# Edge-scored mixture tail of a small vision tower: expert outputs fetched at the end of the count, gates in fewer steps, the many-chunks branch at the end

## The chip, the cores and the metric

One Trainium2 chip, one core. The kernel is written engine by engine: TensorE (PE), VectorE (DVE), ScalarE (ACT), GpSimd (POOL) and SyncE (SP, which here only issues transfers) each run a program of their own and meet at semaphores. The metric is the device time of one execution in microseconds (us), lower is better; the median of three runs before the change is 694.86 us.

## What is computed

64 images of 96x96 become 65 tokens of width 64 each (a two-level wavelet transform, resized and multiplied by a small matrix, plus a class token): 4160 nodes. A four-layer state-space block follows, with a layer normalisation each. The last part, which the change touches, is a graph attention that yields gates for four experts:

```python
h = (x_flat @ W_gat).reshape(M, HEADS, NUM_EXPERTS)
e = leaky_relu(a_src[src] + a_dst[dst])             # 262144 edges + self loops
ee = exp(e - e_max[dst]);  denom = segment_sum(ee, dst)
agg = segment_sum(h[src] * alpha[:, :, None], dst).reshape(M, HEADS * NUM_EXPERTS) + b_gat
scores = _layernorm(agg, ln_gamma, ln_beta).reshape(M, HEADS, NUM_EXPERTS).mean(1)
topk_s, topk_i = top_k(scores, 2);  w = softmax(topk_s)
for ei in range(4):
    g = where(topk_i == ei, w, 0.0).sum(-1)
    out = out + g[..., None] * (gelu(x @ W1[ei] + b1[ei]) @ W2[ei] + b2[ei])
```

Indices beyond the last node are clipped to it, so most edges that are drawn end at the last node. They are counted per source (a histogram); the others are sorted by destination and scanned.

## The kernel before

**Layout.** Nodes lie in 128 partitions of 33 slots. In the tail each step is done for the upper 20 slots (`UP`, slots 13 to 32) and then for the lower 13 (`LOW`).

**Edges.** POOL scatters the live edges into lists by destination (`scatter_block`, line 782), fetches each partition's list, and then gathers the source rows of its edges, one indirect transfer for each of up to 192 columns (`gather_column`, line 720): the first 128 always (`first_in` counts them), then groups of four as far as the data need them (`chunk_pool`, lines 733 to 736; 36 more columns here). It waits until these have landed, signals `gath_in` (line 741), passes a branch and a drain (lines 744 and 746) and gathers the scan results at the ends of the segments (`gather_end`, line 763): 20 for the upper slots out of the first stored table, then 13 for the lower slots out of both.

**The count.** Meanwhile DVE spreads the class codes of 256 columns at a time into `spread` (`count_last_dve`, lines 458 and 460) and PE multiplies them into `bank7` (`count_last_pe`, line 467), in eight groups; `h_used` counts the groups that PE has done. `spread` shares its memory with `ye`, the four experts' outputs, so nothing may be loaded into `ye` before PE's last group.

**Experts.** PE, ACT and SP compute the experts tile by tile between the groups of the count and store each tile to DRAM (`ye_tab`, lines 541 and 545), 33 tiles beside the count and three more after it.

**After the count, DVE** scans the first 128 columns (`scan_scores`, `scan_sums`), copies the count out of PSUM (line 1713, `hsum`), waits for its way through DRAM into node order (`lastc`), sets up the self loops and the last node's share (`graph_start`), adds the bias to three experts' outputs (`add_bias`, line 1067), scans the remaining columns, adds the fourth bias, and then for `UP` and `LOW` in turn merges the gathered scan results (`chunk_merge`), computes the gates (`graph_end`) and weighs the experts (`combine`). Between the merge and the gates of `LOW` stands a branch, `v.If(n > 1)` at line 1733, around a large block for data with more than 192 edges in a partition; n is 1 here, so the block is jumped over.

**SP's queue after the count**, in program order: the first 128 scan columns (line 1403, behind `scan_ok`), the count to DRAM and back (lines 1406 and 1408, with a wait for the first between them), three experts' outputs into `ye` (line 1413), the last expert tiles, the remaining scan columns (line 1418), the fourth expert (line 1421), and the two result parts.

**Normalisation.** Each `layer_norm` (seven of them, beside POOL's scatter) and each `graph_end` scales the sum of squares and adds epsilon on DVE (lines 700 and 1311) before ACT takes the root.

## Time and profile before

| what | us |
|---|---|
| runs | 693.48, 694.86, 696.0 (median 694.86) |
| profiled execution, whole | 694.68 |
| its span, first to last instruction | 692.8 |
| busy: DVE / POOL / PE / ACT | 531.6 / 427.5 / 364.8 / 129.0 |

The profile is one execution. Its page gives busy time by engine, the chain of work that ended last, and groups of instructions; the trace behind it can be asked for instructions in order of time (the timeline), for the records of one source line, and for who waited for whom. In a timeline an engine's name with a q (SPq, POOLq) is its sequencer, which may be a dozen instructions ahead of the engine. Text in brackets at the end of a row is the idle time of the engine before it and what ended it; "issue" is idle time for which the profile shows no other engine or transfer. All times are in us from the start of the span.

### The profile page before, as it was taken

To read this page: it belongs to the slowest core of one execution; us is meant where nothing else is said; L and a number is where in the kernel's file an instruction comes from. 1 tells how busy PE (TensorE), PEld (TensorE's weight loads), DVE (VectorE), ACT (ScalarE), POOL (GpSimd) and SP (SyncE) were. 2 spreads that over 40 slices of the span, in tenths; PEclk is the share of its full clock that TensorE was granted. 3 is DMA by queue.
4 is the path that set the end of the run, shared out by engine and by line. 5 is a ranking of instruction groups with operands and counts; after the bars stand their busy time and mean duration, and the time that the engine had idled before them with its cause. 6 is when DMAs were issued, how large, how long until landed. Compare 5 with 4: busy or idle time off the path is not lost.

```text
span 692.8 us, 10335 instructions
## 1 busy us (share of the span) xinstructions
PE 364.8 (53%) x3377; PEld 306.5 (44%) x3377; DVE 531.6 (77%) x1734; ACT 129.0 (19%) x244; POOL 427.5 (62%) x389
## 2 busy tenths in 40 slices
PE   0769946756156160795979159689698620000000
PEld 0743445756146160795776057659496520000000
DVE  4997887979999989995527899987975282563877
ACT  0111100242424333130203002020203030000312
POOL 1297300477878777777754777777768777367400
PEclk9995557568576675796989669797889855555555
DMA  9500000000000000000442212221202129731010
GB/s 258 140 1 0 0 1 0 3 2 2 1 2 1 1 3 1 2 3 2 90 118 38 36 11 30 31 33 20 41 10 42 10 27 206 89 93 39 7 38 24
DMA packets 49904, 25.31 MB, mean 37 GB/s; under 512 B 43454, under 2 KB 47503, under 8 KB 48699
## 3 DMA queue, kind: packets, MB, share of 16 engines
q1 hardware_dynamic: 36586, 21.80, 12.5%
q0 software_dynamic: 11520, 2.62, 6.3%
q10 hardware_dynamic: 1744, 0.25, 0.3%
q8 instruction: 25, 0.41, 0.3%
q14 instruction: 29, 0.23, 0.1%
HBM read 14.07 MB, written 10.42 MB: 35 GB/s over the span
## 4 chain that ended last, share of the span: by engine, by line
POOL 35%; issue 24%; DVE 21%; DMA 10%; DVEq 6%; PE 1%; SPq 1%; POOLq 1%; ACT 0%; ACTq 0%
POOL late L720 19%; POOL edge_list L782 14%; DMA spread_room<-ye_tab 3%; DMA edge_list<-ring_k,ring_i 2%; DVE oh L944 2%; DVE key L858 2%; DMA ring_k<-tabs 2%; DVE tabs L910 2%; POOL key L763 2%; DVEq L913 1%; DVE key L854 1%; DVE spread_room L1081 1%; DMA late<-in_edge_index 1%; DVEq L1254 1%; DVE tabs L1244 1%
## 5 line engine op out<-in xcount | busy, mean ns | idle before, releaser
L720 POOL DMA_INDIRECT late<-node_tab,srci x164 | 172.0, 1049 | 61.6 <-issue 61.6
L782 POOL DMA_INDIRECT edge_list<-ring_k,ring_i x144 | 157.9, 1096 | 45.3 <-issue 43.5
L467 PE MATMUL bank<-spread_room 128*65 128x64 bf16 x2048 | 129.3, 243 | 57.6 <-DVEq L461 57.6
L467 PEld LDWEIGHTS bank<-spread_room 128*65 128x65 bf16 x2048 | 128.2, 160 | 58.7 <-DVEq L461 58.7
L458 DVE TENSOR_SCALAR spread_room<-hcode 128x512 bf16<-128x512 bf16 x512 | 115.0, 304 | 26.9 <-PE bank L467 26.3
L562 PE MATMUL wide<-eye,u 128*128 128x128 f32 x112 | 23.8, 401 | 81.8 <-DVE u L705 76.4
L562 PEld LDWEIGHTS wide<-eye,u 128*128 128x128 f32 x112 | 21.4, 215 | 82.7 <-DVE u L705 70.7
L529 ACT ACTIVATE oh<-wide,b1c 128x512 f32<-128x512 f32 (+1 forms) x36 | 23.4, 652 | 173.6 <-PE wide L481 173.5
L782 POOL DMA_INDIRECT edge_list<-tabs x16 | 17.7, 1107 | 58.5 <-DVE tabs L994 53.9
L490 PEld LDWEIGHTS wide<-w,oh 128*128 128x128 f32 x264 | 33.9, 200 | 34.7 <-issue 20.7
L991 DVE SCALAR_TENSOR_TENSOR spread_room<-iota,late 128x128 bf16<-128x128 f32 x160 | 44.4, 346 | 0.0
L490 PE MATMUL wide<-w,oh 128*128 128x64 f32 x264 | 38.8, 291 | 10.5 <-ACT oh L529 10.5
L481 PE MATMUL wide<-uT,w 64*128 64x512 f32 (+1 forms) x72 | 37.1, 610 | 0.0
L1216 DVE COPY_PREDICATED late<-tabs,bank 128x768 f32<-128x768 uint16 x33 | 33.9, 1028 | 2.5
L763 POOL DMA_INDIRECT key<-scan_tab,upperi x20 | 21.1, 1053 | 18.3 <-issue 18.3
L1557 PE MATMUL wide<-waver,spread_room 96*96 96x32 f32 x128 | 20.7, 347 | 20.9 <-DMA pick<-c_pick 20.9
L1557 PEld LDWEIGHTS wide<-waver,spread_room 96*96 96x96 f32 x128 | 20.6, 280 | 20.9 <-DMA pick<-c_pick 20.9
L1571 PE MATMUL wide<-spread_room 32*128 32x512 f32 x32 | 26.9, 1031 | 1.1 <-ACT spread_room L1456 1.1
L578 PE MATMUL wide<-wlin,uT 128*128 128x128 f32 x192 | 25.9, 284 | 0.0
L578 PEld LDWEIGHTS wide<-wlin,uT 128*128 128x128 f32 x192 | 23.4, 196 | 0.3
L553 ACT ACTIVATE sq<-xc 128x1024 f32<-128x1024 f32 (+1 forms) x14 | 15.1, 1082 | 42.4 <-DVE xc L694 41.4
L944 DVE TENSOR_TENSOR oh<-tabs,iota_b 128x2048 bf16<-128x2048 bf16 x10 | 22.1, 2283 | 0.5 <-issue 0.5
(312 smaller groups left out, 674.9 us busy)
## 6 DMA issues: line engine op xcount, KB each, us to landing
spread_room<-ye_tab SPq DMA_DIRECT2D x4, 1056.0 KB, 11.8
ye_tab<-oh SPq DMA_DIRECT2D x64, 64.0 KB
late<-node_tab,srci POOLq DMA_INDIRECT x164, 2.4
spread_room<-in_x SPq DMA_DIRECT2D x4, 576.0 KB, 10.1
edge_list<-ring_k,ring_i POOLq DMA_INDIRECT x144
late<-in_edge_index SPq DMA_DIRECT2D x2, 1024.0 KB, 6.2
scan_tab<-late SPq DMA_DIRECT2D x1, 1536.0 KB, 6.0
edge_list<-spread_room SPq DMA_DIRECT2D x4, 264.5 KB, 4.2
```

Source lines behind the costliest of these rows:

```text
L458: v.tensor_scalar(spread_hl[:, d], codes, float(d), None, ALU.is_equal)
L467: m = pe.matmul(bank7[0:DHI, 0:DLO], run[:, 0:DHI], run[:, DHI:DHI + DLO], start=(g == 0 and j == 0), stop=(g == H_GROUPS - 1 and j == HCO ...
L481: pe.matmul(wide[:, (k % 2) * 512:(k % 2) * 512 + n], w1[lo:lo + 64, e, :], rhs, start=True, stop=True).then_inc(hid_mm, 1)
L490: last = pe.matmul(wide[:, (2 + b) * 512 + H * r4:(2 + b) * 512 + H * r4 + H], hidT[:, b, P * r4:P * r4 + P], w2[:, e, :], start=True, sto ...
L562: last = (pe.transpose(wide[:, 128 * i:128 * i + 128], u[:, 2 * i:2 * i + 2, :], eye[:, :]) if i < 16 else pe.transpose(wide[0:64, 2048:20 ...
L578: return pe.matmul(wide[:, 128 * i:128 * i + 128], uT[:, i, :], wlin[:, w, :], start=True, stop=True)
L720: pool.indirect_dma_start(gath[:, l, :], None, node_tab, bass.IndirectOffsetOnAxis(ap=srci[:, l:l + 1], axis=0)).then_inc(signal, 16)
L763: pool.indirect_dma_start(seg[:, k, :], None, table, bass.IndirectOffsetOnAxis(ap=index, axis=0))\
L782: pool.indirect_dma_start(edge_list, bass.IndirectOffsetOnAxis(ap=places, axis=0), keys, None, bounds_check=LIST_ROWS * ROW - 1, oob_is_er ...
L944: v.tensor_tensor(oh[:, q % 2, :, :], bc(cls_tab[:, bass.ds(i * BIG + q * BLK, BLK)], P), mid(iota_b[:, :], BLK), ALU.is_equal).then_inc(o ...
L991: v.scalar_tensor_tensor(unused[:, j, :], iota[:, 0:P], cls[:, j:j + 1], base[:, :], ALU.is_equal, ALU.mult, accum_out=ranks[:, j:j + 1])
L1557: last = pe.matmul(wide[0:SIDE, (i % 4) * 512 + 32 * k:(i % 4) * 512 + 32 * k + 32], xs[:, 4 * i + k, :], waver[:, :], start=True, stop=True)
```

## The change

The three experts' outputs are fetched into `ye` as soon as PE has finished the count (`sp.wait_ge(h_used, H_GROUPS)`), ahead of everything else in SP's queue; the count is copied out of PSUM by ACT instead of DVE, and its way through DRAM follows the expert loads and stands before the first scan columns. The fourth expert is fetched once the last tile is stored, before SP waits for the second scan. In `chunk_merge` the mask of slots without edges is made once, in `chunk_places` (`absent`), and two products with it are dropped. In `graph_end` the mean is subtracted in one fused step, ACT scales and adds epsilon inside its root, gamma and beta are folded (`score_constants`) so that the normalisation is applied to four scores instead of 16 values, and the ranking takes six comparisons in place of twelve and four fills. `LOW` is finished before the branch for more chunks, on every engine; a second ending for all slots (`AGAIN`) overwrites the result if the branch is taken. The diff, cut to its core:

```diff
-        PART_OF = [slice(UPPER, SLOTS), slice(UPPER, SLOTS), slice(0, UPPER)]
+        PART_OF = [slice(UPPER, SLOTS), slice(0, UPPER), slice(0, SLOTS)]
...
-            act.activation(s3[:, :], s2[:, :], ACT.Sqrt).then_inc(rt_ok, 1)
+            act.activation(s3[:, :], s2[:, :], ACT.Sqrt, bias=eps[:, 0:1], scale=1.0 / H).then_inc(rt_ok, 1)
...
-            v.tensor_scalar(s2[:, :], s2[:, :], 1.0 / H, EPS, ALU.mult, ALU.add).then_inc(var_ok, 1)
+            v.drain().then_inc(var_ok, 1)
...
+            v.tensor_scalar(absent, bc(has[:, :], HEADS), -1.0, 1.0e30, ALU.add, ALU.mult)
...
         def chunk_merge(v, at, done):
 
-            hb, mc, old, new, dn = (n4[:, k, at] for k in range(5))
+            mc, cand, old, new, dn = (n4[:, k, at] for k in range(5))
             old_sum, new_sum, got = n16[:, 0, at], n16[:, 1, at], seg[:, at]
             top_, den, num = st[:, at, MX], st[:, at, DN], st[:, at, NM]
-            v.tensor_copy(hb, bc(has[:, at], HEADS))
-            v.drain()
-            v.tensor_scalar(mc, hb, -1.0, 1.0e30, ALU.add, ALU.mult)
-            v.drain()
-            v.tensor_tensor(mc, mc, got[:, :, MX], ALU.add)
-            v.drain()
-            v.tensor_tensor(mc, mc, top_, ALU.max)
+            v.tensor_tensor(cand, got[:, :, MX], absent[:, at], ALU.add)
+            v.drain()
+            v.tensor_tensor(mc, cand, top_, ALU.max)
             v.drain()
             v.tensor_tensor(old, top_, mc, ALU.subtract)
-            v.tensor_tensor(new, got[:, :, MX], mc, ALU.subtract)
-            v.drain()
-            v.tensor_scalar(new, new, 0.0, None, ALU.min)
+            v.tensor_tensor(new, cand, mc, ALU.subtract)
+            v.drain()
+            v.tensor_scalar(new, new, -1.0e4, None, ALU.max)
+            v.drain().then_inc(a_req, 1)
             v.tensor_copy(top_, mc)
-            v.drain().then_inc(a_req, 1)
             v.wait_ge(a_done, done)
-            v.tensor_tensor(new, new, hb, ALU.mult)
-            v.drain()
...
+        def score_constants(v):
+
+            v.tensor_scalar(gamr[:, 1:3, :], gamr[:, 1:3, :], 1.0 / HEADS, None, ALU.mult)
+            v.drain()
+            v.reduce_sum(betar[:, :], gamr[:, 2, :].rearrange("p (a b) -> p b a", a=HEADS), axis=X)
+            v.drain()
+
         def graph_end(v, i):
 
             at = PART_OF[i]
             n = at.stop - at.start
-            inv, agg, x2 = n4[:, 0, at], n16[:, 0, at], n16[:, 1, at]
+            inv, ex, sc, loss = (n4[:, k, at] for k in range(4))
+            cen, x2 = n16[:, 0, at], n16[:, 1, at]
             mean, var = s1[:, at], s2[:, at]
             v.tensor_scalar(inv, st[:, at, DN], 1e-16, None, ALU.add)
             v.drain()
             v.reciprocal(inv, inv)
             v.drain()
-            v.tensor_tensor(heads(agg), heads(st[:, at, NM]), bc4(inv), ALU.mult)
-            v.drain()
-            v.tensor_tensor(agg, agg, mid(gamr[:, 0, :], n), ALU.add)
-            v.drain()
-            v.reduce_sum(mean, agg, axis=X)
-            v.drain()
-            v.tensor_scalar(mean, mean, 1.0 / HE, None, ALU.mult)
-            v.drain()
-            v.tensor_tensor(agg, agg, bc(mean, HE), ALU.subtract)
-            v.drain()
-            v.tensor_tensor(x2, agg, agg, ALU.mult)
+            v.tensor_tensor(heads(cen), heads(st[:, at, NM]), bc4(inv), ALU.mult)
+            v.drain()
+            v.tensor_tensor(cen, cen, mid(gamr[:, 0, :], n), ALU.add)
+            v.drain()
+            v.reduce_sum(mean, cen, axis=X)
+            v.drain()
+            v.scalar_tensor_tensor(cen, bc(mean, HE), -1.0 / HE, cen, ALU.mult, ALU.add)
+            v.drain()
+            v.tensor_tensor(x2, cen, cen, ALU.mult)
             v.drain()
             v.reduce_sum(var, x2, axis=X)
-            v.drain()
-            v.tensor_scalar(var, var, 1.0 / HE, EPS, ALU.mult, ALU.add).then_inc(fin_var[i], 1)
+            v.drain().then_inc(fin_var[i], 1)
+            v.tensor_tensor(x2, cen, mid(gamr[:, 1, :], n), ALU.mult)
+            v.drain()
+            v.reduce_sum(sc, x2.rearrange("p s (a b) -> p s b a", a=HEADS), axis=X)
             v.wait_ge(fin_root[i], 1)
             v.reciprocal(mean, s3[:, at])
             v.drain()
-            v.tensor_tensor(agg, agg, bc(mean, HE), ALU.mult)
-            v.drain()
-            v.tensor_tensor(agg, agg, mid(gamr[:, 1, :], n), ALU.mult)
-            v.drain()
-            v.tensor_tensor(agg, agg, mid(gamr[:, 2, :], n), ALU.add)
-            v.drain()
-            sc, ex, sel = n4[:, 0, at], n4[:, 1, at], n4[:, 2, at]
-            v.reduce_sum(sc, agg.rearrange("p s (a b) -> p s b a", a=HEADS), axis=X)
-            v.drain()
-            v.tensor_scalar(sc, sc, 1.0 / HEADS, None, ALU.mult)
-            v.drain()
-
-            for e in range(EXPERTS):
-                for o in range(EXPERTS):
-                    if o != e:
-                        v.tensor_tensor(n4[:, 3 + e, at, o], sc[:, :, o], sc[:, :, e],
-                                        ALU.is_ge if o < e else ALU.is_gt)
-                    else:
-                        v.memset(n4[:, 3 + e, at, o], 0.0)
-            v.drain()
-            for e in range(EXPERTS):
-                v.reduce_sum(sel[:, :, e], n4[:, 3 + e, at], axis=X)
+            v.tensor_tensor(sc, sc, bc(mean, EXPERTS), ALU.mult)
+            v.drain()
+            v.tensor_tensor(sc, sc, mid(betar[:, :], n), ALU.add)
+            v.drain()
             v.reduce_max(mean, sc, axis=X)
-            v.drain()
-            v.tensor_scalar(sel, sel, 1.5, None, ALU.is_lt)
+            v.memset(x2[:, :, 0:HE:EXPERTS + 1], 0.0)
+            v.drain()
             v.tensor_tensor(ex, sc, bc(mean, EXPERTS), ALU.subtract)
             v.drain().then_inc(fin_req[i], 1)
+
+            for k in range(1, EXPERTS):
+                n_k, step = EXPERTS - k, EXPERTS + 1
+                early_, late_ = sc[:, :, 0:n_k], sc[:, :, k:EXPERTS]
+                v.tensor_tensor(x2[:, :, EXPERTS * k:EXPERTS * k + step * (n_k - 1) + 1:step], early_, late_, ALU.is_ge)
+                v.tensor_tensor(x2[:, :, k:k + step * (n_k - 1) + 1:step], late_, early_, ALU.is_gt)
+            v.drain()
+            v.reduce_sum(loss, x2.rearrange("p s (e o) -> p s e o", o=EXPERTS), axis=X)
+            v.drain()
             v.wait_ge(fin_exp[i], 1)
-            v.tensor_tensor(ex, ex, sel, ALU.mult)
+            v.scalar_tensor_tensor(ex, loss, 1.5, ex, ALU.is_lt, ALU.mult)
             v.drain()
             v.reduce_sum(mean, ex, axis=X)
...
+            ye_rows = ye_tab.rearrange("e (p s) h -> p e s h", s=SLOTS)
+            sp.wait_ge(ye_st, stored_by(9 * (EXPERTS - 1)))
+            sp.wait_ge(h_used, H_GROUPS)
+            for e in range(EXPERTS - 1):
+                sp.dma_start(ye[:, e], ye_rows[:, e]).then_inc(ye_in[0], 16)
+
+            sp.wait_ge(hsum_ok, 1)
+            sp.dma_start(last_tab[0:NODES].rearrange("(a b) -> a b", b=DLO), hsum[:, :]).then_inc(hsum_st, 16)
+            sp.wait_ge(hsum_st, 32)
+            sp.dma_start(lastc[:, :], last_tab.rearrange("(p s) -> p s", s=SLOTS)).then_inc(hsum_in, 16)
+
             first_rows = first_tab.rearrange("(p l) f -> p l f", l=LEAST_COLS)
             rest_rows = rest_tab.rearrange("(p l) f -> p l f", l=CW - LEAST_COLS)
             sp.wait_ge(scan_ok, 1)
             sp.dma_start(first_rows, scans[:, 0:LEAST_COLS, :]).then_inc(first_st, 16)
-
-            sp.wait_ge(hsum_ok, 1)
-            sp.dma_start(last_tab[0:NODES].rearrange("(a b) -> a b", b=DLO), hsum[:, :]).then_inc(hsum_st, 16)
-            sp.wait_ge(hsum_st, 32)
-            sp.dma_start(lastc[:, :], last_tab.rearrange("(p s) -> p s", s=SLOTS)).then_inc(hsum_in, 16)
-
-            ye_rows = ye_tab.rearrange("e (p s) h -> p e s h", s=SLOTS)
-            sp.wait_ge(ye_st, stored_by(9 * (EXPERTS - 1)))
-            for e in range(EXPERTS - 1):
-                sp.dma_start(ye[:, e], ye_rows[:, e]).then_inc(ye_in[0], 16)
             for k in range(sum(TILES) - 1, 9 * EXPERTS):
                 expert_store(sp, k)
+            sp.wait_ge(ye_st, stored_by(9 * EXPERTS))
+            sp.dma_start(ye[:, EXPERTS - 1], ye_rows[:, EXPERTS - 1]).then_inc(ye_in[1], 16)
 
             sp.wait_ge(scan_ok, 2)
             sp.dma_start(rest_rows, scans[:, LEAST_COLS:, :]).then_inc(scan_st, 16)
-
-            sp.wait_ge(ye_st, stored_by(9 * EXPERTS))
-            sp.dma_start(ye[:, EXPERTS - 1], ye_rows[:, EXPERTS - 1]).then_inc(ye_in[1], 16)
 
             sp.wait_ge(chunk_ok, 1)
             n = nc.sync.value_load(ctl[0:1, 1:2], min_val=1, max_val=MAX_CHUNKS)
             sp.wait_ge(fin_out[UP], 1)
             store_nodes(sp, UP, d_out)
+            sp.wait_ge(fin_out[LOW], 1)
+            store_nodes(sp, LOW, d_out)
...
+            act.wait_ge(h_used, H_GROUPS)
+            act.activation(hsum[:, :], bank7[0:DHI, 0:DLO], ACT.Copy).then_inc(hsum_ok, 1)
...
-            v.wait_ge(h_used, H_GROUPS)
-            v.tensor_copy(hsum[:, :], bank7[0:DHI, 0:DLO])
-            v.drain().then_inc(hsum_ok, 1)
             graph_start(v)
+            score_constants(v)
...
             chunk_merge(v, PART_OF[LOW], 5)
+            graph_end(v, LOW)
+            combine(v, LOW)
             with v.If(n > 1):
...
-                v.wait_ge(upper_stored, 1)
+                v.wait_ge(first_done, 1)
                 graph_end(v, AGAIN)
                 combine(v, AGAIN)
-            graph_end(v, LOW)
-            combine(v, LOW)
```

## Rows read from the trace of the kernel before

**Rows 1.** The page, part 4: the chain that ended last, by engine.

```profile
POOL 35%; issue 24%; DVE 21%; DMA 10%; DVEq 6%; PE 1%; SPq 1%; POOLq 1%; ACT 0%; ACTq 0%
```

**Rows 2.** POOL timeline: start, length, engine, line, operation, operands [idle before].

```profile
518.53 11.81 POOL L720 DMA_INDIRECT late<-node_tab,srci  x1 [3.88 <-issue]
...
594.55 0.94 POOL L720 DMA_INDIRECT late<-node_tab,srci  x1 [0.30 <-issue]
...
608.00 1.00 POOL L763 DMA_INDIRECT key<-scan_tab,upperi  x1 [12.50 <-issue]
...
626.10 2.50 POOL L763 DMA_INDIRECT key<-scan_tab,upperi  x1 [0.30 <-issue]
...
633.91 0.94 POOL L763 DMA_INDIRECT key<-scan_tab,upperi  x1 [0.31 <-issue]
```

**Rows 3.** Records of line 746, POOL's sequencer: length in ns, then first and last start.

```profile
L746 POOLq DRAIN  x1: 4242/4242/4242, 603.0 to 603.0; - x1
```

**Rows 4.** PE timeline, last group of the count (x: instructions merged in the row).

```profile
529.60 16.16 PE L467 MATMUL bank<-spread_room 128*65 128x64 bf16 x256 [2.85 <-DVEq L461]
```

**Rows 5.** SP timeline, same columns: transfers issued after the count.

```profile
570.22 0.45 SPq L1406 DMA_DIRECT2D last_tab<-hsum  x1
...
576.33 3.56 SPq L1413 DMA_DIRECT2D spread_room<-ye_tab  x3
...
579.99 25.88 SPq L545 DMA_DIRECT2D ye_tab<-oh  x6
...
618.92 0.43 SPq L1421 DMA_DIRECT2D spread_room<-ye_tab  x1
...
690.01 0.26 SPq L420 DMA_DIRECT2D out_h<-spread_room  x1
```

**Rows 6.** DVE timeline from the last group of the count to the first merge.

```profile
516.36 13.03 DVE L458 TENSOR_SCALAR spread_room<-hcode 128x512 bf16<-128x512 bf16 x64 [4.11 <-PE bank L467]
...
583.13 0.30 DVE L1036 TENSOR_TENSOR u<-xc 128x132 f32<-128x132 f32 x1 [12.99 <-DMA u<-last_tab]
...
598.06 6.89 DVE L1067 TENSOR_TENSOR spread_room<-spread_room,b2r 128x2112 f32<-128x2112 f32 x3 [7.13 <-DMA spread_room<-ye_tab]
...
625.41 2.36 DVE L1067 TENSOR_TENSOR spread_room<-spread_room,b2r 128x2112 f32<-128x2112 f32 x1 [6.92 <-DMA spread_room<-ye_tab]
...
636.25 0.20 DVE L1261 COPY u<-has 128x80 f32<-128x80 f32 x1 [8.48 <-DMA key<-scan_tab,upperi]
```

**Rows 7.** POOL timeline, one scatter column beside DVE.

```profile
175.84 1.94 POOL L782 DMA_INDIRECT edge_list<-ring_k,ring_i  x1 [0.30 <-issue]
```

**Rows 8.** DVE timeline at the same moment: two additions back to back.

```profile
175.70 2.43 DVE L1662 TENSOR_TENSOR u<-u,sq 128x1024 f32<-128x1024 f32 x2
```

**Rows 9.** DVE timeline of the tail: gates of UP, merge and gates of LOW.

```profile
640.97 0.20 DVE L1293 TENSOR_SCALAR u<-xc 128x80 f32<-128x80 f32 x1
...
646.44 0.49 DVE L1315 TENSOR_TENSOR sq<-sq,s 128x320 f32<-128x320 f32 x1
...
647.01 0.49 DVE L1317 TENSOR_TENSOR sq<-sq,gamr 128x320 f32<-128x320 f32 x1
...
649.24 0.20 DVE L1330 TENSOR_TENSOR u<-u 128x20 f32<-128x20 f32 x1
...
654.01 4.29 DVE L1074 TENSOR_TENSOR spread_room<-spread_room,u 128x1280 f32<-128x1280 f32 x3
...
664.66 0.21 DVE L1261 COPY u<-has 128x52 f32<-128x52 f32 x1
...
671.59 0.21 DVE L1293 TENSOR_SCALAR u<-xc 128x52 f32<-128x52 f32 x1 [2.94 <-issue]
...
682.30 2.90 DVE L1074 TENSOR_TENSOR spread_room<-spread_room,u 128x832 f32<-128x832 f32 x3
```

**Rows 10.** Records of line 700, the scaling in each layer normalisation.

```profile
L700 DVE TENSOR_SCALAR s<-s x7: 182/183/184, 146.0 to 301.5; 128x33 f32<-128x33 f32 x7
```

**Rows 11.** DVE timeline, first step on the fetched edge lists.

```profile
364.20 0.32 DVE L1118 TENSOR_SCALAR key<-iota,ecnt 128x192 f32<-128x192 f32 x1 [12.83 <-POOLq L717]
```

More of the change, by code:

```diff
@@ L59 @@
 DHI, DLO = 65, 64
-ENDINGS = ["upper", "upper_again", "lower"]
-UP, AGAIN, LOW = 0, 1, 2
+ENDINGS = ["upper", "lower", "again"]
+UP, LOW, AGAIN = 0, 1, 2
 CODES = 2 * DHI
@@ L241, in tower @@
         n4, gates = u_room(P, 8, SLOTS, HEADS), u_room(P, SLOTS, EXPERTS)
+        absent = n4[:, 7]
         lastc = u_room(P, SLOTS)
@@ L272, in tower @@
         gamr = sb("gamr", [P, 3, HE])
+        betar = sb("betar", [P, EXPERTS])
+        eps = sb("eps", [P, 1])
         w1 = sb("w1", [P, EXPERTS, HID])
@@ L365, in tower @@
         res_in = sem("residual_loaded")
-        upper_stored = sem("upper_output_stored")
-        again_out = sem("upper_output_stored_again")
+        first_done = sem("first_result_stored")
+        again_out = sem("output_stored_again")
         fin_var = [sem(f"{w}_variance_ready") for w in ENDINGS]
@@ L1088, in finish_act @@
             act.wait_ge(fin_var[i], 1)
-            act.activation(s3[:, at], s2[:, at], ACT.Sqrt).then_inc(fin_root[i], 1)
+            act.activation(s3[:, at], s2[:, at], ACT.Sqrt, bias=eps[:, 0:1], scale=1.0 / HE).then_inc(fin_root[i], 1)
             act.wait_ge(fin_req[i], 1)
@@ L1314, in graph_end @@
             v.drain()
[L1315 removed]
+            v.tensor_tensor(sc, sc, bc(mean, EXPERTS), ALU.mult)
             v.drain()
[L1317 removed]
+            v.tensor_tensor(sc, sc, mid(betar[:, :], n), ALU.add)
             v.drain()
[L1319 removed]
+            v.reduce_max(mean, sc, axis=X)
+            v.memset(x2[:, :, 0:HE:EXPERTS + 1], 0.0)
             v.drain()
[L1321 to L1339 removed]
             v.tensor_tensor(ex, sc, bc(mean, EXPERTS), ALU.subtract)
             v.drain().then_inc(fin_req[i], 1)
+            for k in range(1, EXPERTS):
[6 more added lines that the diff above has]
+            v.drain()
             v.wait_ge(fin_exp[i], 1)
[L1343 removed]
+            v.scalar_tensor_tensor(ex, loss, 1.5, ex, ALU.is_lt, ALU.mult)
             v.drain()
@@ L1426, in _ @@
             store_nodes(sp, UP, d_out)
+            sp.wait_ge(fin_out[LOW], 1)
+            store_nodes(sp, LOW, d_out)
             with sp.If(n > 1):
+                sp.wait_ge(d_out, 16 * 3)
+                sp.sem_inc(first_done, 1)
                 with sp.Fori(1, n) as t:
@@ L1431, in _ @@
                     sp.dma_start(rest_rows, scans[:, LEAST_COLS:, :]).then_inc(scan_st, 16)
-                sp.wait_ge(d_out, 16)
-                sp.sem_inc(upper_stored, 1)
                 sp.wait_ge(fin_out[AGAIN], 1)
                 store_nodes(sp, AGAIN, again_out)
-                sp.wait_ge(again_out, 16)
-            sp.wait_ge(fin_out[LOW], 1)
-            store_nodes(sp, LOW, d_out)
+                sp.wait_ge(again_out, 16 * 2)
             sp.wait_ge(d_out, 16 * 3)
@@ L1492, in _ @@
             merge_act(act, PART_OF[LOW])
+            finish_act(act, LOW)
             with act.If(n > 1):
@@ L1499, in _ @@
                 finish_act(act, AGAIN)
-            finish_act(act, LOW)
         @block.gpsimd
@@ L1512, in _ @@
             pool.memset(ones_f[:, :], 1.0)
+            pool.memset(eps[:, :], EPS)
             pool.memset(zero_b[:, :], 0.0)
```

1 line of the change is left out of this document (removed).

## The prediction

> **What bounds the kernel now.** I read the chain first, then POOL's timeline, then what DVE and SP do beside it. The chain is POOL's for the largest share, and most of its "issue" is the short gap between two of POOL's transfers [rows 1]. POOL gathers columns until 595.5, is idle for 12.50, and starts the 20 end gathers at 608.00; the last starts at 633.91, and DVE, idle for 8.48, starts the merge 2.34 later, at 636.25 [rows 2, 6]. So POOL sets the time up to 636.25. From there on DVE works almost without a pause, step by step behind its own drains, to the last store, issued around 690 [rows 5, 9]. The other waits of DVE, 12.99 for the count, 7.13 and 6.92 for expert loads [rows 6], lie ahead of 636.25 and are slack.
>
> PE ends the count at 545.76 [rows 4], yet the three expert loads are issued at 576.33 [rows 5] and are in use at 598.06 [rows 6]. What they do to POOL is in its gap of 12.50: the sequencer's drain starts at 603.0 and takes 4.24, and 0.7 later the first end gather starts [rows 2, 3]. POOL's wait for its columns therefore ended at 603.0, 8.4 after the last one was started; an undisturbed gather takes 2.34 to land. The last columns were about 6.1 late, and what ran beside them were the three loads and the tile stores between 576.33 and 605.87 [rows 5].
>
> **Expert loads at the end of the count.** They move from 576.33 to about 546, thirty us earlier and nearly fifty ahead of the last columns. With no other change the wait ends at 594.55 + 2.34 = 596.9 instead of 603.0: 6.1 saved on the path. What stands behind the new waits in SP's queue: the count's store waits for ACT's copy (ACT is idle then) and runs behind the loads, and the first scan's store stands behind the count's receipt. Even if loading takes its old 21.7 us (576.33 to 598.06), that ends at 567.5, before the first scan does (the store behind it went out just ahead of 570.22 [rows 5]). The loads now fall on the last of the first 128 columns; I let the first scan start 0 to 8 late. DVE covers that: its waits of 12.99 and 7.13 for count and loads go away, 20 us of slack. The fourth expert's load took 6.5 (618.92 to 625.41 [rows 5, 6]); it now follows the last tile store, somewhere between 572 and 600. If it lands on the last columns it can give back up to the 6.1; I take nothing, since most of that stretch lies before them.
>
> **The biases move onto POOL's gathers.** Before, DVE added three biases from 598.06 to 604.95 while POOL was idle. With both waits gone, the graph's start (583.13 to 590.93, 7.8 long) begins at 570 to 573 and the adds run from about 579 to 587, in the middle of POOL's columns. The trace shows what an add does to a column: beside the fourth one (625.41 to 627.77) a gather took 2.50 instead of 0.94 and ended 0.83 after the add [rows 2, 6]. With two additions back to back a column was let in between them: it took 1.94 and ended 0.86 after the first [rows 7, 8]. So one column passes per add. An add takes 2.30 and a column 1.24 with its gap, which is 1.05 lost per add, and about 0.6 more for the first: 3 x 1.05 + 0.6 = 3.8. Bounds: nothing, if the columns slip between; 6.9, if POOL is held off for all three, as one column at 518.53 was for 11.81, to the end of 64 comparisons in a row [rows 2, 6]. I take 3.8, because the rows that are additions say so.
>
> The Trainium skill ("SBUF — State Buffer", section "SBUF: two separate sides") says that DVE and GpSimd share one port pair by an exclusive lock, held by whoever started for the whole instruction. The 2.50 of rows 2 agrees; the page does not say who goes next between two adds, so by it both 3.8 and 6.9 are open, and the second is a rival below.
>
> **The mask** (`absent`) adds one DVE step of 0.2 to 0.3 [rows 6, 9] between two groups of the count. The stall at 518.53 ends with DVE's comparisons, so it passes to POOL: +0.25 (0 to 0.3).
>
> POOL's sum: the last column starts at 594.55 + 0.25 + 3.8 = 598.6, lands at 600.9, and 5.0 later (603.0 to 608.00) the end gathers start, at 605.9: 2.1 earlier. Bounds: 6.1 earlier, or 10.3 if the drain of 4.24 was itself held by DVE, to 1.1 later. The 28.25 from 608.00 to 636.25 stay; the second scan and the fourth add lie beside them as before.
>
> **The merge.** `UP` takes 4.72 (636.25 to 640.97). Three of its steps go (mask copy, mask scaling, product), at 0.28 each: 0.20 for 80 elements and a gap of 0.08, which is what separates 646.44 + 0.49 from 647.01 [rows 9]. The copy of the maxima moves behind the request to ACT, 0.1. Together 0.95; `LOW` (664.66 to 668.65) loses 0.9.
>
> **The gates** of `UP` take 13.04 (640.97 to 654.01). Two scalings of about 0.25 go (0.18 in line 700's rows [rows 10] and the gap): 0.5. Two passes over 320 elements at 0.57 become two over 80 at 0.3: 0.55. The quarter's scaling goes: 0.28. The gamma product and its reduction now run while ACT takes the root, which hides about 0.4. From the ranking to the weights it takes 4.77 (649.24 to 654.01); of the new order I make 3.7: two steps of 0.3, then six comparisons (1.0) and one reduction (0.8), which hide ACT's exponential, then 0.3 and three steps of 0.33. That is 1.05 less, 2.8 in all (bounds 2.0 to 3.3, for strided operands that cost more or ACT answering late). `LOW` takes 10.71 (671.59 to 682.30); the same steps, narrower, give 2.2.
>
> **The branch.** DVE is idle for 2.94 before 671.59, and "issue" says that no engine or transfer ended it [rows 9]: this is the jump over the block for more chunks. It leaves the path: 2.9. At the end DVE and SP still jump, but after the last store is issued at 690.01 the span goes on for 2.8 anyway, waiting for it to land; I add 0.2 (0 to 2.9).
>
> The Trainium skill ("Runtime: NRT & Kernel Launch", section "Instruction fetch mechanics") says that a taken branch out of the prefetched window stalls until the target is fetched. By that rule the jump is moved, not removed, and if SP pays it in full ahead of its last wait the sum gives back up to 0.7 more.
>
> **Nothing** from the seven normalisations: 7 x 0.26 of DVE time beside POOL's scatter, and DVE then waits 12.83 for POOL's lists [rows 10, 11]; it would count only if those 12.8 were used up. The same for folding gamma and beta (two small steps in DVE's slack).
>
> **Sum.** 2.1 + 0.95 + 0.9 + 2.8 + 2.2 + 2.9 - 0.2 = 11.65. The profiled execution took 694.68 (span 692.8), so 683.0 of it; the median of the runs is 0.2 higher: 683.2.
>
> **Rivals.**
> - The adds cost POOL nothing: 3.8 better, 679.4. For it: most columns beside DVE's work keep 0.94 to 1.0; against it: the 2.50 beside the same instruction.
> - POOL gains nothing: all three adds hold it off, or the fourth expert's load hits the last columns. POOL's term is then 1.1 later instead of 2.1 earlier: 686.4. For it: the 11.81; against it: rows 7 and 8.
> - Slower: POOL is held off through everything DVE now does without a pause, from the first scan's sums to the last add, some 25 us. Without any hold the sum is 15.4; each us of hold costs one, so from 17.5 on the kernel is slower by over 0.3%, and at 25 it takes 704. For it: one hold of 11.81; against it: before, the graph's start (583.13 to 590.93) ran beside POOL's columns too, and they were all started by 594.55.
> - The removed steps are not what the path consists of, and the time stays within 0.3%.
>
> **How the numbers follow.** Forecast 0.45, adds free 0.25, POOL gains nothing 0.23, slower 0.04, unchanged 0.03. A difference of 0.3% is about what a measurement of this kernel can tell from none. Faster by more than that 0.93, within 0.03, slower 0.04. The range runs from the adds being free with a little of the drain gone, 677.5, to the third case with a tail at its lower bounds, 687.5.
>
> **What would show it.** In the profile after: expert loads issued at about 546; adds near 580 with columns of 2 to 3 us beside them; POOL's gap after the last column about 7 instead of 12.50; first end gather near 606, merge near 634; gates of `UP` about 10.2 and of `LOW` about 8.5; no gap of 2.9 between merge and gates of `LOW`. I would be wrong if POOL's gap stayed at 12, if a second stall like the one at 518.53 appeared, or if that one vanished (then up to 11 us faster than said).

## The result and the profile after

| | us |
|---|---|
| runs of the changed kernel, median | 688.71 |
| ratio to the kernel before (95% interval) | 0.9877 (0.9837 to 0.9918): 8.5 faster |
| a second set, taken with the experiments | median 685.58, ratio 0.9861 (0.9833 to 0.9889): 9.7 faster |
| profiled execution after, span | 698.2, 696.0 |

The forecast was 683.2, that is 11.65 faster. Two of the five runs behind the median, 698.2 and 696.88, were slow, and the ratio goes by the other three. In the profiled execution of after (698.2) one scatter column was held for 12.80, ahead of the first gather; of the change, only the shorter normalisations lie there, and whether they make such a hold likelier is not shown. The times are therefore compared from the first gather of a column on (370.19 before, 382.86 after, both in POOL's timeline): from there the end of the span is 322.6 away before and 313.1 after, 9.5 nearer. The first gather before:

```profile
370.19 0.95 POOL L720 DMA_INDIRECT late<-node_tab,srci  x1 [8.29 <-issue]
```

The page of after, chain by engine, the answer to [rows 1]:

```profile
POOL 40%; issue 27%; DVE 18%; DMA 8%; DVEq 4%; PE 1%; POOLq 1%; SPq 1%; ACT 0%
```

POOL's timeline of after (start, length, engine, line, operation, operands [idle before]), the answer to [rows 2]:

```profile
307.36 12.80 POOL L784 DMA_INDIRECT edge_list<-ring_k,ring_i  x1 [0.30 <-issue]
...
382.86 0.94 POOL L722 DMA_INDIRECT late<-node_tab,srci  x1 [7.56 <-issue]
...
595.59 2.52 POOL L722 DMA_INDIRECT late<-node_tab,srci  x1 [0.30 <-issue]
598.41 1.97 POOL L722 DMA_INDIRECT late<-node_tab,srci  x1 [0.30 <-issue]
600.69 1.96 POOL L722 DMA_INDIRECT late<-node_tab,srci  x1 [0.30 <-issue]
...
609.20 0.94 POOL L722 DMA_INDIRECT late<-node_tab,srci  x1 [0.30 <-issue]
619.95 1.01 POOL L765 DMA_INDIRECT key<-scan_tab,upperi  x1 [9.81 <-issue]
...
645.66 0.94 POOL L765 DMA_INDIRECT key<-scan_tab,upperi  x1 [0.30 <-issue]
```

Three columns are long, and POOL's gap after the last column is 9.81, where it was 12.50. The drain in it has its old length [rows 3]:

```profile
L748 POOLq DRAIN  x1: 4242/4242/4242, 615.0 to 615.0; - x1
```

SP's timeline of after, the answer to [rows 5]:

```profile
557.55 1.28 SPq L1400 DMA_DIRECT2D spread_room<-ye_tab  x3
...
586.32 0.32 SPq L1410 DMA_DIRECT2D scan_tab<-late  x1
586.74 15.57 SPq L548 DMA_DIRECT2D ye_tab<-oh  x6
603.97 0.47 SPq L544 DMA_DIRECT2D ye_tab<-oh  x1
606.57 0.33 SPq L1414 DMA_DIRECT2D spread_room<-ye_tab  x1
...
691.96 0.26 SPq L423 DMA_DIRECT2D out_h<-spread_room  x1
```

The three loads are out some thirty us earlier against the first gather, as meant. But the first scan's store, the tile stores and the fourth load now follow each other right up to the last column.

DVE's timeline of after, the answer to [rows 6, 9]:

```profile
565.73 1.43 DVE L1224 TENSOR_TENSOR late<-late 128x512 f32<-128x512 f32 x1 [24.51 <-DMA late<-node_tab,srci]
...
594.94 6.90 DVE L1069 TENSOR_TENSOR spread_room<-spread_room,b2r 128x2112 f32<-128x2112 f32 x3 [0.43 <-issue]
614.87 0.80 DVE L1224 TENSOR_TENSOR late<-late 128x256 f32<-128x256 f32 x1 [13.04 <-POOLq L742]
...
648.10 0.24 DVE L1264 TENSOR_TENSOR u<-key,u 128x80 f32<-128x80 f32 x1 [17.29 <-DMA key<-scan_tab,upperi]
...
651.83 0.20 DVE L1298 TENSOR_SCALAR u<-xc 128x80 f32<-128x80 f32 x1
...
662.04 4.30 DVE L1076 TENSOR_TENSOR spread_room<-spread_room,u 128x1280 f32<-128x1280 f32 x3
...
672.70 0.21 DVE L1264 TENSOR_TENSOR u<-key,u 128x52 f32<-128x52 f32 x1
...
675.81 0.21 DVE L1298 TENSOR_SCALAR u<-xc 128x52 f32<-128x52 f32 x1
...
684.26 2.90 DVE L1076 TENSOR_TENSOR spread_room<-spread_room,u 128x832 f32<-128x832 f32 x3
```

The adds start at 594.94 and the three long columns lie beside them. The last columns have landed at 614.87 less a little, 5.7 after the last one started. From the first merge (648.10) to the end it is 47.90, where it was 56.55: 8.65 less, nearly the whole gain.

### The profile page after: what moved, and what is told of

Its sections match the earlier page's. It is cut to its first block, busy times and chain, and to the rows that moved or that the text cites. A ratio compares the mean times of both kernels' runs of the same rounds, so it can differ in the third digit from the quotient of the medians.

```text
span 696.0 us, 10286 instructions
## 1 busy us (share of the span) xinstructions
PE 379.7 (55%) x3377; PEld 316.4 (45%) x3377; DVE 522.8 (75%) x1691; ACT 129.5 (19%) x245; POOL 443.4 (64%) x390
## 4 chain that ended last, share of the span: by engine, by line
POOL 40%; issue 27%; DVE 18%; DMA 8%; DVEq 4%; PE 1%; POOLq 1%; SPq 1%; ACT 0%
POOL late L722 25%; POOL edge_list L784 13%; DMA edge_list<-ring_k,ring_i 2%; DVE oh L946 2%; DMA ring_k<-tabs 2%; DVE key L860 2%; DVE tabs L912 2%; POOL key L765 1%; DVEq L915 1%; DVE key L856 1%; DVE spread_room L1083 1%; DMA late<-in_edge_index 1%; DMA edge_list<-tabs 1%; DMA late<-node_tab,srci 1%; DVE spread_room L1076 1%
## 5 line engine op out<-in xcount | busy, mean ns | idle before, releaser
L722 POOL DMA_INDIRECT late<-node_tab,srci x164 | 174.6, 1065 | 60.2 <-issue 60.2
L784 POOL DMA_INDIRECT edge_list<-ring_k,ring_i x144 | 170.5, 1184 | 45.2 <-issue 43.1
L461 DVE TENSOR_SCALAR spread_room<-hcode 128x512 bf16<-128x512 bf16 x512 | 113.0, 298 | 26.9 <-PE bank L470 26.3
L493 PEld LDWEIGHTS wide<-w,oh 128*128 128x128 f32 x264 | 39.4, 228 | 44.3 <-issue 24.4
L493 PE MATMUL wide<-w,oh 128*128 128x64 f32 x264 | 44.7, 322 | 15.6 <-ACT oh L532 15.6
L484 PE MATMUL wide<-uT,w 64*128 64x512 f32 (+1 forms) x72 | 42.8, 694 | 0.0
L1224 DVE TENSOR_TENSOR late<-late 128x512 f32<-128x512 f32 (+1 forms) x2 | 2.2, 1114 | 37.5 <-DMA late<-node_tab,srci 24.5
L581 PE MATMUL wide<-wlin,uT 128*128 128x128 f32 x192 | 27.8, 298 | 0.0
L581 PEld LDWEIGHTS wide<-wlin,uT 128*128 128x128 f32 x192 | 25.4, 210 | 0.3
```

Source lines behind the costliest of these rows:

```text
L461: v.tensor_scalar(spread_hl[:, d], codes, float(d), None, ALU.is_equal)
L484: pe.matmul(wide[:, (k % 2) * 512:(k % 2) * 512 + n], w1[lo:lo + 64, e, :], rhs, start=True, stop=True).then_inc(hid_mm, 1)
L493: last = pe.matmul(wide[:, (2 + b) * 512 + H * r4:(2 + b) * 512 + H * r4 + H], hidT[:, b, P * r4:P * r4 + P], w2[:, e, :], start=True, sto ...
L581: return pe.matmul(wide[:, 128 * i:128 * i + 128], uT[:, i, :], wlin[:, w, :], start=True, stop=True)
L722: pool.indirect_dma_start(gath[:, l, :], None, node_tab, bass.IndirectOffsetOnAxis(ap=srci[:, l:l + 1], axis=0)).then_inc(signal, 16)
L784: pool.indirect_dma_start(edge_list, bass.IndirectOffsetOnAxis(ap=places, axis=0), keys, None, bounds_check=LIST_ROWS * ROW - 1, oob_is_er ...
```

## The experiments

Every profiled execution is cut at the same four places: the first gathered column, the last one, the first end gather, the first merge (POOL's and DVE's timelines), and the end of the span. All are differences of start times; D runs to the end of the span.

| kernel | ratio to before (interval) | A: columns | B: last column to first end gather | C: to first merge | D: merge to end |
|---|---|---|---|---|---|
| before | 1 | 224.36 | 13.45 | 28.25 | 56.55 |
| after | 0.9877 | 226.34 | 10.75 | 28.15 | 47.90 |
| after, again | 0.9861 (0.9833 to 0.9889) | 227.42 | 11.03 | 28.00 | 47.93 |
| tail only | 0.9862 (0.9828 to 0.9895) | 223.26 | 14.38 | 28.33 | 47.93 |
| transfers only | 0.9983 (0.9959 to 1.0008) | 226.60 | 10.71 | 28.22 | 57.00 |
| fourth load late | 0.9826 (0.9795 to 0.9856) | 226.48 | 9.32 | 28.49 | 47.98 |
| adds in the gap | 0.9899 (0.9856 to 0.9942) | 222.96 | 13.46 | 29.98 | 48.32 |
| branch back | 0.9849 (0.9799 to 0.9899) | 227.78 | 10.75 | 28.20 | 49.86 |
| tile stores first | 0.9844 (0.9798 to 0.9889) | 226.08 | 8.61 | 28.56 | 47.97 |
| tile stores first, adds in the gap | 0.9846 (0.9804 to 0.9888) | 223.06 | 11.41 | 30.46 | 48.32 |
| after, drains | 0.9702 (0.9664 to 0.9741) | 213.86 | 15.20 | 28.11 | 47.92 |
| before, drains | 0.9858 (0.9821 to 0.9895) | 216.58 | 14.14 | 28.93 | 56.70 |
| all together | 0.9743 (0.9706 to 0.9780) | 212.24 | 18.21 | 28.06 | 48.21 |
| stores after the columns | 0.9695 (0.9668 to 0.9723) | 217.64 | 10.56 | 27.53 | 48.36 |

Kernels that do the same up to the first end gather differ a little too: A is 226.34, 227.42 and 227.78 for after, after again and branch back, and B 10.75, 11.03 and 10.75. A difference of less than 1.4 in A, or of 0.3 in B, therefore says nothing.

### The changed kernel again

No edit.

> The changed kernel once more, for a second profile. Theory A (the gain is the tail, about 8.6 us from the start of the first merge to the end; in POOL's part the 6.1 us that the early expert loads give are eaten by the three bias adds, 3.6, and by the fourth expert's load that now lands on the last columns, 3.3): ratio to the kernel before about 0.988; the scatter column of 12.80 at 307.36 in the first profile is a chance hold and need not come again; POOL's gap between the last column and the first end gather stays near 9.8. Theory B (POOL's term of -2.1 is there and the first profile was merely disturbed): ratio 0.984, gap near 7.

B is 11.03 and POOL's gap 10.09; the scatter column of 12.80 did not come back, and the span was 682.8. A + B is 0.6 longer than before the change, D is 8.6 shorter. Theory A.

### The tail alone

SP's order and DVE's copy of the count as before; merge, gates, normalisation and branch as after.

```diff
...
-            act.activation(hsum[:, :], bank7[0:DHI, 0:DLO], ACT.Copy).then_inc(hsum_ok, 1)
...
+            v.wait_ge(h_used, H_GROUPS)
+            v.tensor_copy(hsum[:, :], bank7[0:DHI, 0:DLO])
...
```

> The changed kernel with the old order of transfers and with the count copied out of PSUM by DVE again: only merge, gates, normalisations and branch are changed. Theory A: the whole gain is here, 8 to 9 us less than the kernel before (686 to 687), POOL's gap back at about 12.5 and the bias adds in it. Theory B: 9.55 from the tail without the 2.1 of POOL, so 2 us slower than the changed kernel.

0.9862 against 0.9861 for the whole change: the whole gain is here. B is 14.38, A + B 237.64, before 237.81.

### The transfers alone

The kernel before with the new order in SP's queue and ACT's copy of the count.

> The kernel before with the new order of transfers and the count copied out by ACT, and nothing else. Theory A: no gain, between 1 us less and 1 us more than the kernel before; three columns of about 2 to 2.5 us beside the bias adds, POOL's gap about 9.8. Theory B: 2.1 us less.

0.9983, with an interval that holds 1. The two halves are in the table: B falls by 2.74, A grows by 2.24. Theory A.

### The fourth load back behind the second scan

```diff
-            sp.wait_ge(ye_st, stored_by(9 * EXPERTS))
-            sp.dma_start(ye[:, EXPERTS - 1], ye_rows[:, EXPERTS - 1]).then_inc(ye_in[1], 16)
             sp.wait_ge(scan_ok, 2)
             sp.dma_start(rest_rows, scans[:, LEAST_COLS:, :]).then_inc(scan_st, 16)
+            sp.wait_ge(ye_st, stored_by(9 * EXPERTS))
+            sp.dma_start(ye[:, EXPERTS - 1], ye_rows[:, EXPERTS - 1]).then_inc(ye_in[1], 16)
```

> The changed kernel with the fourth expert's load put back behind the store of the second scan. Theory A: the load at the last columns is what keeps POOL's gap at 9.8; without it the columns land 3.3 sooner, the gap is about 6.5, and the kernel is 3.3 us faster than the changed one. Rival: the gap is made of the tile stores (the last at 604) or of POOL's own drain of 4.24, and stays within 0.5 of 9.8; no change.

POOL's timeline around the last column:

```profile
595.81 0.95 POOL L722 DMA_INDIRECT late<-node_tab,srci  x1 [0.30 <-issue]
605.13 1.01 POOL L765 DMA_INDIRECT key<-scan_tab,upperi  x1 [8.37 <-issue]
```

The median is 2.8 below that of the changed kernel in the same set, and B is 1.7 shorter than in its second profile (1.4 than in its first). So the load on the last columns does cost, but half of the 3.3 expected: the columns still landed 4.2 after the last start, not 2.34.

### The adds in POOL's gap

```diff
...
+            v.wait_ge(gath_in, 1)
             v.wait_ge(ye_in[0], 16 * (EXPERTS - 1))
             for e in range(EXPERTS - 1):
                 add_bias(v, e)
...
-            v.wait_ge(gath_in, 1)
```

> The changed kernel with the three bias adds moved behind DVE's wait for the last columns, so that they fall into POOL's gap as before the change. Theory A (each add keeps one column about 1.05 us longer, 3.6 to 4.1 in all): the columns beside 580 to 590 take 0.94 again, the last one starts 3.6 sooner, one or two end gathers are held by the last add instead (1 to 1.6 given back): 2 to 3 us faster than the changed kernel. Rival (what POOL loses beside DVE it loses anyway, to the drain or to the end gathers): within 0.5 us of the changed kernel.

No gain: the rival. This profile has a scatter column of 12.80 again (at 305.17), so it too is read from the first gather on. A fell by 4.46 against the changed kernel's second profile, as it should, and the long columns are gone. But B grew by 2.43 and C by 1.98: the last columns landed 8.4 after the last start (603.54 to 611.92), and the last add held the first end gather.

```profile
603.54 0.95 POOL L722 DMA_INDIRECT late<-node_tab,srci  x1 [0.31 <-issue]
617.00 2.63 POOL L765 DMA_INDIRECT key<-scan_tab,upperi  x1 [12.51 <-issue]
```

So POOL's own instructions were not what the end of the columns waited for; their transfers were.

### The branch back in its place

SP, ACT and DVE with the last lines of before, `LOW` finished behind the block.

```diff
             chunk_merge(v, PART_OF[LOW], 5)
-            graph_end(v, LOW)
-            combine(v, LOW)
             with v.If(n > 1):
                 ...
+            graph_end(v, LOW)
+            combine(v, LOW)
```

> The changed kernel with the branch for more chunks back between the merge and the gates of the lower slots, on every engine. Theory A: the gap of 2.9 before the gates comes back and the end of the span, 4.0 from the last store's issue to the end, goes back to 2.8: 1.7 us slower than the changed kernel. Rival (the jump at the end costs nothing, as forecast with 0.2): 2.7 us slower.

The times alone don't separate it from the changed kernel (0.9849, wide interval). The profile does: D is 1.93 longer. DVE's and SP's timelines of this kernel:

```profile
663.96 0.21 DVE L1298 TENSOR_SCALAR u<-xc 128x52 f32<-128x52 f32 x1 [2.96 <-issue]
```

```profile
680.30 0.26 SPq L423 DMA_DIRECT2D out_h<-spread_room  x1
```

The gap of 2.96 is back, and from the last store to the end of the span (683.1) it takes 2.8 again, where it takes 4.0 with the branch at the end.

### Tile stores ahead of the first scan

The fourth load late as above, and the loop of the last tile stores moved ahead of `sp.wait_ge(scan_ok, 1)`.

> The changed kernel with the fourth expert's load behind the second scan's store, and with the last six tile stores ahead of the wait for the first scan in SP's queue. Theory A (the last columns land late, 4.2 us after their start instead of 2.4, because the tile stores run beside them until 592): POOL's gap falls from 8.37 to about 6.6, another 1.8 us faster than with the fourth load moved alone. Rival (4.2 is what a column takes behind eleven others in POOL's own queue): gap stays at 8.4, no change.

The stores are out by 574.6 instead of 592.6, and B is 0.7 shorter than with the fourth load moved alone; POOL's gap is 7.67, between the 6.6 of theory A and the 8.4 of the rival. The time shows no gain over that kernel (0.9844 and 0.9826, overlapping). Little of the lateness was theirs.

### Tile stores first and adds in the gap

> The changed kernel with the fourth expert's load behind the second scan's store, the last tile stores ahead of the wait for the first scan, and the three bias adds behind DVE's wait for the last columns. Theory A (moving the adds alone gained nothing because the columns then ended 8.4 us before they landed, amid the tile stores): with the stores gone by 575 the last columns land 2.4 to 3.5 after their start, and 2 to 3.6 us are gained on the kernel with the adds where the change put them. Rival (POOL's columns cannot be had sooner by taking the adds away): no gain on that kernel.

The rival again: 0.9846 against 0.9844. This kernel has no transfers beside the last twelve us of columns but the columns' own, and it shows best what happens to them. Its DMA queues in three stretches, 560 to 570, 572 to 580 and 580 to 592 (queue: packets, MB, share of the 16 engines' time; then issues: KB each, median us to landing):

```profile
late<-node_tab,srci POOLq DMA_INDIRECT x8, 3.0
```

```profile
scan_tab<-late SPq DMA_DIRECT2D x1, 1536.0 KB, 6.4
late<-node_tab,srci POOLq DMA_INDIRECT x7, 6.8
```

```profile
q0 software_dynamic: 302, 0.12, 85.6%
...
late<-node_tab,srci POOLq DMA_INDIRECT x10, 6.8
```

A column lands 3.0 after its issue until the first scan's 1.5 MB are stored, and 6.8 while they are. Afterwards nothing but columns moves, 0.12 MB in 12 us, and a column still takes 6.8: the queue stays as late as it has become, while POOL feeds it a column every 1.25. In the kernel with tile stores first and the adds where the change put them, POOL pauses for three adds (columns at 584.66, 587.49 and 589.76), and the same queue catches up. Its stretches 580 to 592 and 592 to 600:

```profile
late<-node_tab,srci POOLq DMA_INDIRECT x7, 6.7
```

```profile
q0 software_dynamic: 189, 0.07, 17.0%
...
late<-node_tab,srci POOLq DMA_INDIRECT x6, 3.3
```

What the adds take from POOL, 3.6, is what the transfers catch up, 3.4. That is why moving the adds won nothing twice.

### Drains in the bursts of comparisons

```diff
             for d in range(DLO * part // parts, DLO * (part + 1) // parts):
                 v.tensor_scalar(spread_hl[:, d], codes, float(d), None, ALU.is_equal)
+                if d % 4 == 3:
+                    v.drain()
```

> The changed kernel with a drain of DVE behind every fourth comparison in the bursts of 64 that spread the count's classes, and nothing else. Theory A (a burst of comparisons without a gap can keep POOL out until its end): the column of about 8.9 us near 519 with the idle 3.25 before it becomes columns of about 1 us, the time between first gather and last falls by about 10, and the kernel is 8 to 11 us faster than the changed one; no scatter column above 5. Rival (the hold has another cause, a late list or a transfer): the same column stays, and the time is the changed kernel's or up to 2 us longer by the drains.

674.58, eleven us less than the changed kernel. The burst that held POOL in the changed kernel's second profile, POOL's row and DVE's:

```profile
519.02 8.92 POOL L722 DMA_INDIRECT late<-node_tab,srci  x1 [3.25 <-issue]
528.25 0.94 POOL L722 DMA_INDIRECT late<-node_tab,srci  x1 [0.30 <-issue]
```

```profile
513.67 13.31 DVE L461 TENSOR_SCALAR spread_room<-hcode 128x512 bf16<-128x512 bf16 x64 [4.11 <-PE bank L470]
526.91 0.21 DVE L463 TENSOR_SCALAR spread_room<-hcode 128x256 bf16<-128x256 bf16 x1
```

And with drains:

```profile
524.42 1.02 POOL L724 DMA_INDIRECT late<-node_tab,srci  x1 [0.30 <-issue]
525.75 1.02 POOL L724 DMA_INDIRECT late<-node_tab,srci  x1 [0.30 <-issue]
527.08 0.95 POOL L724 DMA_INDIRECT late<-node_tab,srci  x1 [0.30 <-issue]
```

```profile
523.80 16.80 DVE L461 TENSOR_SCALAR spread_room<-hcode 128x512 bf16<-128x512 bf16 x64 [4.12 <-PE bank L472]
```

The held column ends 0.8 after the burst; with drains the columns pass at 0.95 to 1.02 all through it, and the burst takes 3.5 longer, which DVE has. A is 13.6 shorter, 9.4 against the tail-only kernel, which like this one has no adds among its columns. B is 4.2 longer: the last columns now have the first scan's store and the tile stores beside them, and land 10.1 after their issue (median in 575 to 580). Theory A.

### The same drains before the change

> The kernel before, with a drain of DVE behind every fourth comparison, and nothing of the change. Theory A (the hold is no part of the change, and without it the columns reach the late expert loads): the time between first gather and last falls by about 10.9, but the three loads, issued around 580 to 585, now lie on the last columns for their whole length, and POOL's gap grows from 12.5 to 18 or 19: 688 to 691, so that the same drains are worth 10.4 us to the changed kernel and some 5 us to this one; the difference is the POOL term that the early loads were forecast to bring. Rival (the drains are worth the same to both): 684 to 685.

685.75, some ten us less than before, nearly what the drains were worth to the changed kernel. My figure of 688 to 691 missed: the expert loads did not stay at 580 to 585, they were issued at 568.44, because they wait behind the first scan and the scan came earlier with the columns. B is 14.14, not 18 or 19. With drains in both, the change is worth a ratio of 0.9702 / 0.9858 = 0.984, about 11 us; in the profiles, from the first gather on, 11.26: 8.78 in D and 2.48 up to the merge.

### All that helped, together

Drains behind every eighth comparison, the count's store and return ahead of the loads, tile stores ahead of the first scan, fourth load late, adds in the gap.

> All that helped, together: the changed kernel with a drain behind every eighth comparison, SP's queue after the count in the order count's store and return, three loads, tile stores, first scan, second scan, fourth load, and the three adds behind DVE's wait for the last columns. Theory A: the columns end near 581, land 2.4 to 3.5 later, the gap is 6.6 to 8 instead of 14.3, and one end gather is held by an add: 666 to 670. Rival (drains of eight leave the hold, or the early count is late for the graph's start and DVE becomes the bound): 674 or more.

The rival: 676.73, no better than the drains alone. The columns were the shortest of all (212.24), but B is 18.21. The tile stores took until 588 beside the loads, and the first scan's store, which the end gathers read, stood behind them and was issued at 588.14 (the changed kernel with drains had it out at 573.19). The columns themselves had landed by 587.26, where DVE's wait for them ended, and POOL's drain ahead of the end gathers began only at 593.5.

```profile
598.43 0.94 POOL L767 DMA_INDIRECT key<-scan_tab,upperi  x1 [17.27 <-issue]
```

This kernel shows something else. Its columns were late without the first scan's store: after the three loads (issued at 555.08, with tile stores beside them) a column still took about 7 when nothing but columns moved, here from 572.5 to 575.

```profile
q0 software_dynamic: 70, 0.03, 93.3%
...
late<-node_tab,srci POOLq DMA_INDIRECT x2, 7.1
```

### Stores after the columns

Drains behind every eighth comparison, the count's store and return ahead of the loads, and tile stores, fourth load and second scan behind a wait for the columns:

```diff
             sp.dma_start(first_rows, scans[:, 0:LEAST_COLS, :]).then_inc(first_st, 16)
+            sp.wait_ge(gath_in, 1)
```

> The changed kernel with a drain behind every eighth comparison and with this order in SP's queue after the count: the count's store and return, the three loads, the first scan, then a wait for the last columns, and only behind it the tile stores, the fourth load and the second scan. Theory A (what decides when the last columns land is how late their own transfers have become by the traffic beside them; the loads and the first scan alone bring a column from 3 to 7 us, the tile stores on top to 10): the columns' wait ends near 587, the drain and the first end gather follow at once, the gap is 11 to 12 instead of 14.3 in the kernel with drains of four and 17.3 in the one with the first scan behind the tile stores; 668 to 671. Rival (the tile stores do nothing to the columns): gap 14 or more, 674 to 676.

673.7, where 668 to 671 was expected; it can't be told from the drains alone (0.9695 and 0.9702). POOL's gap is 9.62, better than the 11 to 12 of theory A and far from the 14 of its rival, but the adds had come back among the columns (A 217.64). A + B is 228.20 against 229.06: keeping the tile stores away won about 1 us there, which is no more than profiles of like kernels differ by. Both versions beat the kernel before by 3%.

## Why the prediction was right in sign and 2 to 3 us too large

**The tail** went as worked out, term by term. From the rows above and [rows 6, 9]: merge of `UP` 3.73, 0.99 less (0.95 forecast); gates of `UP` 10.21, 2.83 less (2.8); merge of `LOW` 3.11, 0.88 less (0.9); gates of `LOW` 8.45, 2.26 less (2.2); the gap of 2.94 gone (2.9).

**The end** was mis-sized: 0.2 forecast to be given back, 1.25 measured. From the last store's issue to the end it takes 2.8 before (690.01 to 692.8) and 4.0 after (691.96 to 696.0), and the branch put back takes it to 2.8 again. The jump did not hide wholly behind the store's landing. Moving the branch is worth 1.7 to 1.9, not 2.7. The Trainium skill ("Runtime: NRT & Kernel Launch", section "Instruction fetch mechanics") says that a taken branch out of the prefetched window stalls; by that rule the jump was moved and not removed, and the trace agrees (4.0 at the end instead of 2.8). The "up to 0.7 more" that the prediction allowed for it has no working behind it, and it was 1.05 more than the 0.2 taken.

**POOL's term** is the step that failed: 2.1 forecast; in A + B a gain of 0.7 and of 0.5 (after, transfers alone) and a loss of 0.6 and of 0.7 (after again, branch back) were measured, which is nothing. Its parts:
- The adds among the columns cost 3.6 in the first profile (2.52, 1.97 and 1.96 where 0.94 is usual), 3.8 forecast. The size was right.
- "With no other change the wait ends at 594.55 + 2.34" was wrong. The three loads had long landed, but the last columns still landed 5.7 after their start. I had put all 6.1 of lateness down to the loads and the tile stores, and had not looked at the transfer just ahead of them in the same queue, the first scan's store of 1.5 MB. It makes a column late by 4, and the columns' queue does not catch up by itself in the twelve us behind it (tile stores first, adds in the gap). Loads and tile stores did the same without it (all together). Moving the loads away removed one of two causes that each sufficed.
- The fourth load on the last columns cost 1.4 to 1.7 more, where I took nothing (0 to 6.1). The tile stores cost 0.7. Of the 3.3 by which the last columns still land late (5.7 against 2.34), some 1.2 is left, whose cause was not tested.
- So the two errors hide each other in part: had the adds been free, as the first rival said, the columns would have landed later by as much. The adds cost POOL 3.6 and the kernel nothing.

The time came out near what the second rival gave, 686.4, and in part for a reason it names: the fourth load. The rival's other reason, three adds held as one, did not happen: three columns passed, one per add.

**What would prove me wrong** in the prediction: POOL's gap did not stay at 12, and it did not fall to 7. A second long stall did come in the first profile, the scatter column of 12.80, but ahead of the first gather and not in the later profile of the same kernel; it came again with the adds in the gap.

**The hold** of 11.81 at 518.53 [rows 2] had nothing to do with the change: drains remove it before and after, for ten and eleven us. With it gone the change is worth about 11, close to the 11.65 of the sum, and POOL's part 2.5 in one pair of profiles, but not by the way forecast: the columns then end ahead of DVE's adds, so that these fall into the gap.

Open is why the columns' queue recovered from the three loads in the kernel with tile stores first and adds in the gap (a median landing of 4.6 in 545 to 560 and 3.0 in 560 to 570, at nearly POOL's full pace), but not from the first scan's store, nor from the loads in the kernel with all together.

## What to carry to other kernels

When a wait ends late, list every transfer that was issued in the stretch before it, also the one ahead of those you mean to move: if two of them each suffice, moving one gains nothing. Price an instruction that slows the issue of transfers by when the transfers land, not by when they are issued. And look for the longest single instruction on the critical engine before costing small steps: one held column was worth more than this whole change.

## What the runs showed of the hardware

- A burst of 64 back-to-back comparisons on DVE (0.21 each) can hold one POOL transfer to the end of the burst. Each of the ten profiles without drains has such a hold, the longest of each 8.90 to 12.80; in other bursts of the same kernel POOL's columns pass at about 1. In the four profiles with a drain of DVE behind every fourth or eighth comparison, at 0.2 to 0.3 per drain, the longest transfer of POOL is 3.58. The Trainium skill ("SBUF — State Buffer", section "SBUF: two separate sides") says that the shared port pair is held for the whole instruction. It does not say who gets it between two instructions; a column that waited for one comparison would wait 0.21, and here it waited for some forty (8.92 at 0.21 each). What passes the pair on between two comparisons was not tried beyond the drains.
- Indirect transfers of POOL that became 4 us late beside a 1.5 MB store stayed late for 12 us after it (6.8 each, 85.6% of the engines' time for 0.12 MB), and recovered when POOL paused for 3.6 us (3.3 each, 17.0%). Behind three loads of 1056 KB each they stayed late in the kernel with all together (7.1) and recovered in the one with tile stores first and adds in the gap (3.0).
- POOL's drain ahead of the end gathers takes 4.24 whenever it comes, at 603.0 before, at 615.0 after, and in all fourteen profiles.
